# Order of the instructions on TensorE in a fused attention and expert-mixture layer: matmuls one step behind their producer, or directly after it

### What is the reference?

```python
h = ln(x)
Q = h @ W_Q.T; K = h @ W_K.T; invQ = Q @ W_inv.T; invK = K @ W_inv.T

def branch(Q, K, V, W, U, b):                      # K_experts = 8, R = 64
    xV = einsum('btd,kdr->btkr', Q, V)
    cum = cumsum(einsum('btd,kdr->btkr', K, W), axis=1)
    g = gelu(Q @ router_w1.T + router_b1)          # 1024 wide
    weights = softmax(g @ router_w2.T + router_b2 + expert_bias)   # 8 wide
    out = einsum('btkr,kdr->btd', xV * cum * weights[..., None], U) + weights @ b
    return out / arange(1, T + 1)[None, :, None]

fwd = branch(Q, K, V_fwd, W_fwd, U_fwd, b_fwd)
inv = branch(invQ, invK, W_inv_exp, V_inv, U_inv, b_inv)
return x + (fwd + 0.5 * inv) @ W_O.T
```

### Which lines change?

Three things are put in another order; the instructions themselves stay the same. The logits matmul of each group is added directly behind its Gelu. The softmax pieces of a branch follow its router stage directly, instead of being hooked into later stages, and each weight replication comes in its own chunk. The broadcast of the layernorm statistics of the next block comes ahead of `emit_out` instead of behind it.

```diff
--- before.py
+++ after.py
@@ -830,17 +830,9 @@
                    e.copy(dst[:, oc * SB:(oc + 1) * SB], b["f32"][:, 0:SB]),
                    reads=[bq["res"]], writes=[res[dkey]], tag=f"B_{nm}ev{s}_{oc}")
 
-    def emit_h(s, bs, wname, lgsb, lgkey, finish_prev=None):
+    def emit_h(s, bs, wname, lgsb, lgkey):
         wt, wres = wuse(s, wname)
         blg = take_bank(pin=True)
-
-        def lg_mm(jc, hb, hbr):
-            te(lambda e, b=blg, hb=hb, jc=jc:
-               e.matmul(b["f32"][0:8, 0:SB], R2Tb[:, jc * 8:(jc + 1) * 8], hb,
-                        start=(jc == 0), stop=(jc == NCH - 1)),
-               reads=[hbr, res["R2Tb"]], writes=[blg["res"]], tag=f"B{bs}_lg{s}_{jc}")
-
-        pend = None
         for jc in range(NCH):
             bh = take_bank()
             mm_group([(bh["f32"][:, 0:SB], wt[:, c * D + jc * 128: c * D + (jc + 1) * 128],
@@ -851,20 +843,13 @@
             ae(lambda e, b=bh, hb=hb, jc=jc:
                e.activation(hb, b["f32"][:, 0:SB], AF.Gelu, bias=r1bS[:, jc:jc + 1]),
                reads=[bh["res"], res["r1bS"]], writes=[hbr], tag=f"B{bs}_hev{s}_{jc}")
-            if jc == 0 and finish_prev is not None:
-                finish_prev()
-            if pend is not None:
-                lg_mm(*pend)
-            pend = (jc, hb, hbr)
-
-        def finish():
-            lg_mm(*pend)
-            ve(lambda e, b=blg, lgsb=lgsb:
-               e.tensor_scalar_add(lgsb, b["f32"][0:8, 0:SB], bias2),
-               reads=[blg["res"], res["bias2"]], writes=[res[lgkey]],
-               tag=f"B{bs}_lgev{s}")
-            unpin(blg)
-        return finish
+            te(lambda e, b=blg, hb=hb, jc=jc:
+               e.matmul(b["f32"][0:8, 0:SB], R2Tb[:, jc * 8:(jc + 1) * 8], hb,
+                        start=(jc == 0), stop=(jc == NCH - 1)),
+               reads=[hbr, res["R2Tb"]], writes=[blg["res"]], tag=f"B{bs}_lg{s}_{jc}")
+        ve(lambda e, b=blg, lgsb=lgsb: e.tensor_scalar_add(lgsb, b["f32"][0:8, 0:SB], bias2),
+           reads=[blg["res"], res["bias2"]], writes=[res[lgkey]], tag=f"B{bs}_lgev{s}")
+        unpin(blg)
 
     def emit_smx_pre(s, bs, lgsb, lgkey, wts, wtsk):
         btA = take_bank(pin=True)
@@ -915,20 +900,6 @@
            reads=[btB["res"]], writes=[res[wfmk]], tag=f"B{bs}_wfm{s}")
 
     def emit_ywxv(s, bs, Vp, Vpk, Wp, Wpk, carry, carryk, hook=None):
-        P2, P2k = (P2F, "P2F") if bs == "F" else (P2I, "P2I")
-
-        def wrep_p2(kc):
-            bwr = take_bank()
-            mm_group([(bwr["f32"][:, 0:SB], EselB[:, kc * 128:(kc + 1) * 128],
-                       wfmF if bs == "F" else wfmI)],
-                     bwr, reads=[res["EselB"], res["wfmF" if bs == "F" else "wfmI"]],
-                     tag=f"B{bs}_wrep{s}_{kc}")
-            ve(lambda e, b=bwr, kc=kc:
-               e.tensor_mul(rch(P2, kc), rch(cumS, kc), b["f32"][:, 0:SB]),
-               reads=[res["cumS"], bwr["res"]], writes=[res[P2k]],
-               tag=f"B{bs}_p2{s}_{kc}")
-
-        pend_kc = None
         for kc in range(NKRCH):
             byw = take_bank()
             mm_group([(byw["f32"][:, 0:SB],
@@ -955,10 +926,15 @@
             ve(lambda e, b=bxv, kc=kc: e.tensor_tensor(rch(cumS, kc), rch(cumS, kc),
                                                        b["f32"][:, 0:SB], ALU.mult),
                reads=[bxv["res"]], writes=[res["cumS"]], tag=f"B{bs}_p1{s}_{kc}")
-            if pend_kc is not None:
-                wrep_p2(pend_kc)
-            pend_kc = kc
-        wrep_p2(pend_kc)
+            bwr = take_bank()
+            mm_group([(bwr["f32"][:, 0:SB], EselB[:, kc * 128:(kc + 1) * 128], wfmF if bs == "F" else wfmI)],
+                     bwr, reads=[res["EselB"], res["wfmF" if bs == "F" else "wfmI"]],
+                     tag=f"B{bs}_wrep{s}_{kc}")
+            P2, P2k = (P2F, "P2F") if bs == "F" else (P2I, "P2I")
+            ve(lambda e, b=bwr, kc=kc, P2=P2:
+               e.tensor_mul(rch(P2, kc), rch(cumS, kc), b["f32"][:, 0:SB]),
+               reads=[res["cumS"], bwr["res"]], writes=[res[P2k]],
+               tag=f"B{bs}_p2{s}_{kc}")
 
     def emit_out(s):
         wt, wres = wuse(s, "UFUI")
@@ -1015,32 +991,29 @@
         if s + 1 < NSB:
             emit_load(s + 1, extra=(fence1 if s + 1 == 1 else ()))
             emit_proj(s + 1)
-        finF = emit_h(s, "F", "R1T", lgsbF, "lgsbF")
+        emit_h(s, "F", "R1T", lgsbF, "lgsbF")
+        emit_smx_pre(s, "F", lgsbF, "lgsbF", wtsBF, "wtsBF")
         wstream(s, "UFUI")
         wstream(s, "WOT")
-        finI = emit_h(s, "I", "R1TI", lgsbI, "lgsbI",
-                      finish_prev=lambda s=s, f=finF:
-                      (f(), emit_smx_pre(s, "F", lgsbF, "lgsbF",
-                                         wtsBF, "wtsBF")))
+        emit_h(s, "I", "R1TI", lgsbI, "lgsbI")
+        emit_smx_pre(s, "I", lgsbI, "lgsbI", wtsBI, "wtsBI")
         emit_smx_mid(s, "F", wtsBF, "wtsBF")
         if s + 1 < NSB:
             wstream(s + 1, "WQT")
         emit_ywxv(s, "F", Vfb, "Vfb", Wfb, "Wfb", carryF, "carryF",
-                  hook=lambda s=s, f=finI:
-                  (f(),
-                   emit_smx_pre(s, "I", lgsbI, "lgsbI", wtsBI, "wtsBI"),
-                   emit_smx_mid(s, "I", wtsBI, "wtsBI"),
-                   emit_smx_back(s, "F", wfmF, "wfmF", wtsBF, "wtsBF")))
+                  hook=lambda s=s: (emit_smx_back(s, "F", wfmF, "wfmF",
+                                                  wtsBF, "wtsBF"),
+                                    emit_smx_mid(s, "I", wtsBI, "wtsBI")))
         emit_ywxv(s, "I", Vixb, "Vixb", Wiyb, "Wiyb", carryI, "carryI",
                   hook=lambda s=s: emit_smx_back(s, "I", wfmI, "wfmI",
                                                  wtsBI, "wtsBI"))
         if s + 1 < NSB:
             emit_stats_head(s + 1)
             emit_stats_tail(s + 1)
+            emit_stats_bcast(s + 1)
         emit_out(s)
         if s + 1 < NSB:
             wstream(s + 1, "WKT")
-            emit_stats_bcast(s + 1)
         emit_wo(s)
         if s + 1 < NSB:
             wstream(s + 1, "R1T")
```

### Where does the old version spend its time?

How to read it: one execution, slowest core, us unless ns; L and a number is a source line. 1 busy time by engine, 2 the same in 40 slices (tenths; PEclk the granted TensorE clock), 3 DMA queues, 4 the chain that set the end, 5 groups by cost and what they waited for, 6 DMA issues and landing times.

```text
span 1552.5 us, 16780 instructions; the slowest of 8 cores (1534.0 to 1552.5 us)
## 1 busy us (share of the span) xinstructions
PE 1327.7 (86%) x5496; PEld 512.8 (33%) x5496; DVE 445.9 (29%) x756; ACT 417.2 (27%) x523; POOL 45.8 (3%) x90
## 2 busy tenths in 40 slices
PE   1496776429899989998998899899988999999897
PEld 0142222104333333433343334333433343334332
DVE  0002333241153115312431343143314321540151
ACT  2235542123221322132312231213222222213201
POOL 0010000000000000000000000000000000000000
PEclk9697887659999999999999999999999999999999
DMA  8647667663202720352044205510631162116101
GB/s 190 129 133 221 170 166 211 145 215 136 108 1 83 243 109 0 123 203 108 1 163 163 109 1 179 201 55 7 235 138 55 54 226 100 55 54 217 55 0 55
DMA packets 35970, 186.93 MB, mean 120 GB/s; under 512 B 2152, under 2 KB 2176, under 8 KB 27056
## 3 DMA queue, kind: packets, MB, share of 16 engines
q0 software_dynamic: 10928, 135.52, 28.0%
q1 hardware_dynamic: 24960, 50.33, 9.7%
HBM read 172.31 MB, written 31.46 MB: 131 GB/s over the span
## 4 chain that ended last, share of the span: by engine, by line
PE 67%; DMA 21%; DVE 5%; issue 3%; ACT 3%; DVEq 0%; ACTq 0%; SPq 0%; POOLq 0%
PE pb L344 63%; DMA outT<-ybuf 6%; DMA ybuf<-xT 6%; DMA xt<-xT 3%; PE pb L839 3%; DMA wsA<-WQT 1%; DMA wsB<-WKT 1%; DMA wsA<-WOT 1%; DVE ybuf L760 1%; PE pb L910 1%; DMA scr_WQT<-wsA 1%; PE pb L873 1%; DVE cumS L939 1%; ACT L852 1%; DMA wsB<-Uf 1%
## 5 line engine op out<-in xcount | busy, mean ns | idle before, releaser
L344 PE MATMUL pb<-Qfm,wsC 128*128 128x512 bf16 x512 | 128.5, 399 | 18.7 <-DVE ybuf L760 18.7
L852 ACT ACTIVATE hsb<-pb,r1bS 128x512 bf16<-128x512 f32 x128 | 87.3, 687 | 193.5 <-PE pb L344 189.9
L344 PE MATMUL pb<-Qfm,wsA 128*128 128x512 bf16 x512 | 130.2, 400 | 0.0
L344 PE MATMUL pb<-yb,wsA 128*128 128x512 bf16 x512 | 114.0, 384 | 7.6 <-DVE yb L815 7.6
L344 PE MATMUL pb<-ff,wsC 128*128 128x512 bf16 x512 | 113.3, 383 | 1.0 <-ACT ff L983 1.0
L344 PE MATMUL pb<-yb,wsB 128*128 128x512 bf16 x512 | 111.8, 379 | 0.0
L760 DVE TENSOR_TENSOR ybuf<-ybuf,pb 128x512 f32<-128x512 f32 x64 | 44.0, 687 | 216.0 <-DMA ybuf<-xT 179.6
L830 ACT CAST Qfm<-pb 128x512 bf16<-128x512 f32 x64 | 37.4, 585 | 199.2 <-PE pb L344 199.2
L809 DVE TENSOR_TENSOR lntmp<-ybuf,pb 128x4096 bf16<-128x4096 f32 x8 | 35.4, 4422 | 145.7 <-PE pb L344 145.7
L344 PEld LDWEIGHTS pb<-Qfm,wsC 128*128 128x128 bf16 x512 | 47.6, 101 | 87.0 <-issue 44.5
L344 PEld LDWEIGHTS pb<-yb,wsA 128*128 128x128 bf16 x512 | 50.5, 99 | 71.0 <-issue 12.1
(11 more groups left out here) (220 smaller groups left out, 1327.8 us busy)
## 6 DMA issues: line engine op xcount, KB each, us to landing
xt<-xT SPq DMA_DIRECT2D x8, 2048.0 KB, 15.1
ybuf<-xT SPq DMA_DIRECT2D x8, 2048.0 KB, 14.8
wsA<-scr_WQT POOLq DMA_DIRECT2D x8, 2048.0 KB, 8.1
wsB<-scr_WKT POOLq DMA_DIRECT2D x8, 2048.0 KB, 8.1
wsC<-scr_R1T POOLq DMA_DIRECT2D x8, 2048.0 KB, 9.9
wsA<-scr_R1TI POOLq DMA_DIRECT2D x8, 2048.0 KB, 10.3
wsB<-scr_UFUI POOLq DMA_DIRECT2D x8, 2048.0 KB, 8.3
wsC<-scr_WOT POOLq DMA_DIRECT2D x8, 2048.0 KB, 8.1
```

The lines of the kernel that those rows point to most:

```text
L344: insts.append(eng.matmul(o, l, r, start=(i == 0), stop=(i == n - 1)))
L852: e.activation(hb, b["f32"][:, 0:SB], AF.Gelu, bias=r1bS[:, jc:jc + 1]),
```

### How fast was the old version?

| | before |
|---|---|
| device time, median of 2 runs | 1558.21 us (1551.2 to 1565.22) |
| profiled execution, its own time | 1554.06 us |
| its span on the slowest core | 1552.5 us |
| TensorE matmul busy | 1327.7 us (86%) |
| VectorE busy | 445.9 us (29%) |
| ScalarE busy | 417.2 us (27%) |
| mean granted TensorE clock, cores 0 to 7 | 0.924 to 0.931 |
| TensorE waits for the logits of branch I / F | 20.3 us / 8.0 us, 8 times each |
| TensorE waits for the Gelu tile (logits matmul) | 3.4 us, 7 times |

### What did the forecast say?

The prediction took the kernel to be bound by TensorE's nearly back-to-back in-order queue. Its terms, 133 + 38 + 13 - 13 = 171 us on 1558, gave a forecast of 1730 us, range 1690 to 1840.

### What happened to the run time?

New time over old: 1.1546, so slower.

The kernel after takes 1800.81 us at the median of its runs (1779.05 to 1947.99), the kernel before 1555.69 us beside it. The ratio is 1.1546, 95% interval 1.1495 to 1.1597: slower by 240 us (0.1546 x 1555.69), with 232 to 248 us as the interval. The longest times of both kernels come from runs in which one die had a lower clock; the ratios in this document leave such runs out, the medians do not.

A forecast was written before the change was run, and what follows sets the result against it.

The forecast's parts named there:

- Gelu term: Router stages: each logits matmul waits for its own Gelu, starting 1.04 us later in 128 groups, 133 us lost.
- broadcast term: Statistics broadcast ahead of output projection: 3.4 us wait plus some 2 us slow clock in seven blocks, 38 us lost.
- Weight replication 13 us lost: Weight replication waits for the 0.57 us copy of the weights: about 0.8 us twice per block, 13 us lost.
- logits of branch I 13 us saved: Second branch's logits no longer held behind the VectorE scan: wait from 2.67 us to about 1, 13 us saved.
- The fear of a clock that stays at 1.2 GHz through the router stages: Router stages, a third idle: TensorE's clock might fall from 2.4 to 1.2 GHz, putting the time well above the sum.

### Why was the prediction right, and which of its terms were off?

**The main cause of the slowdown is the wait for the Gelu.** With each logits matmul directly behind its Gelu, TensorE's in-order queue stands still until ScalarE is through: 128 waits and 148.7 us, against 7 waits and 3.4 us before. With that order alone the kernel took 1695.4 us, 137 us over before; with only the lag put back into the changed kernel (for all but the last group of each router stage) it took 1619.84 us, 169 us less than the changed kernel by the ratios (1.0455 against 1.1546). When three more matmuls were queued ahead of each logits matmul, the period of a group fell from 3.30 to 2.65 us, just the 0.65 us that three matmuls last, and the kernel took 1696.96 us. So the cost is the part of the Gelu that no queued work covers. The prediction (slower, 1730 us, 1690 to 1840) named this mechanism and gave 171 us; 240 came. The Gelu term and the broadcast term were too small, and the cost of the parts together was missing.

**Gelu term, 1.04 us per group and 133 us: a little short.** This term let each logits matmul start 1.04 us later, at the end of its Gelu plus the signal. The period grew from 2.14 to 3.30 us, 1.16 us. The signal was taken to need 0.12 us; the logits matmul starts 0.25 us after the end of the Gelu. 128 x 1.16 = 148 us. A term was also missing: the first Gelu of a block loads its table first, and the lag had hidden this too, but for the 3.4 us of wait that the kernel before had there.

The timeline of the changed kernel at the head of a router stage:

```profile
1288.48 2.35 PE L344 MATMUL pb<-Qfm,wsC 128*128 128x512 bf16 x8 [3.80 <-DVE ybuf L760]
1290.92 1.28 ACT L844 ACT_TABLE_LOAD   x1 [7.23 <-PE pb L344]
1292.21 0.69 ACT L844 ACTIVATE hsb<-pb,r1bS 128x512 bf16<-128x512 f32 x1
...
1293.04 0.59 PE L847 MATMUL pb<-hsb,R2Tb 128*8 128x512 bf16 x1 [2.21 <-ACT hsb L844]
```

The wait is 2.21 us here, 1.12 us more than the 1.09 us of the others; eight times makes 9 us. The Trainium skill, page "ScalarE: Activation LUTs", section "What ACT_TABLE_LOAD costs", gives about 1283 ns for a table load and about 1380 ns more for a drain. The trace agrees on the load (8 of them, 1283 ns each). The drain doesn't show: ScalarE was idle before these loads, but before the loads for the exponential its last Gelu had ended only 0.02 us earlier, and in both cases the activation starts 0.01 us after the end of the load.

**Broadcast term, 3.4 us of wait and 2 us of clock in 7 blocks, 38 us: mis-sized.** Moving the broadcast of the statistics ahead of the output projection alone cost 60 us (1614.15 us). The wait was right: 3.64 us, 25 us over 7 blocks. The clock was not. The broadcast's own float32 matmuls and the first groups of the output projection ran at 1.2 GHz: in the changed kernel 68 us at half clock in that stretch against 1 before (68 us too with the move alone), which loses 34 us, nearly 5 a block where 2 were given. And the broadcast matmuls had stood between the last eviction of the output projection and W_O; without them TensorE waits 1.0 us there in each block, 8.1 us in all against 1.0 (7.9 us with the move alone). 25 + 34 + 7 = 66 us, of which about 5 came back in other stages, in the router above all.

These rows show TensorE alone in six stretches of the changed kernel (stretch, its length, busy us, instructions, granted clock, share of DMA, GB/s): the head and the rest of the router stage of branch F, then of branch I, then the broadcast with the head of the output projection, and the rest of that:

```profile
1288.48:1298.29 9.81, 6.56 (x19) 0.65 0.29 124
1298.29:1317.79 19.50, 12.95 (x55) 1.00 0.00 0
1319.15:1324.53 5.38, 3.94 (x12) 0.68 0.86 353
1324.53:1347.81 23.28, 15.46 (x64) 1.00 0.00 1
1214.60:1222.29 7.69, 7.69 (x14) 0.56 0.00 0
1222.29:1240.00 17.71, 17.71 (x71) 1.00 0.00 1
```

The clock is low in the three stretches that follow a break in the steady work (a wait of 3.80 us; a wait of 0.99 us with four transposes of 8 columns behind it; a wait of 3.64 us) and full in the steady rest.

**Weight replication 13 us lost, logits of branch I 13 us saved: right for the waits.** The replications wait 7.3 + 6.5 = 13.8 us; the wait for branch I's logits fell from 20.3 to 8.0 us. With this part alone, and the last logits matmul of each stage behind its Gelu, the kernel took 1567.94 us, 8 us more by the ratio. The last logits matmuls of the 16 router stages alone make 16 x 1.16 = 19 us of loss; against it stood a gain that the prediction did not have, 44 us at half clock against 76 before, which is 16 us.

**The terms were added, and they do not quite add.** The three parts, each changed alone in the kernel before, cost 137 (logits order) + 60 (broadcast) + 8 (softmax order) = 205 us, against 240 for all three (surplus 35, give or take 13). With only the broadcast put back into the changed kernel it took 1745.69 us, 188 us over before where the other two parts cost 145 alone, so the surplus lies between the logits order and the softmax order. Two parts of it can be seen. With the logits order alone, TensorE had 104 waits for a Gelu, because the transposes of branch F's logits covered the first one of branch I; with all parts it had 128, of which the softmax order alone explains 16. That leaves 8 waits, 9 us. And the changed kernel worked 157 us at half clock, where the kernel before had 76 and the changes of the three parts taken singly would make that 101: half of the difference, 28 us, is lost. The gain in clock that the softmax order had by itself is gone beside the logits order. The 9 and the 28 us together, 37 us, are the surplus within its uncertainty. Why the clock falls more often with both orders changed is not shown.

**The fear of a clock that stays at 1.2 GHz through the router stages did not come true.** The prediction put its upper bound at 1840 us for this case. The steady groups kept the full clock. So it is partly luck that the measured time, about 1800 us, lies in the range: the room left for this case was filled by the broadcast, the longer signal and table load, and the clock losses at the heads of the stages.

### What carries over to other kernels?

On an engine that runs in order, a small dependent instruction costs the whole latency of its producer, not its own length: here 0.38 us of matmul cost 1.16 us more each, 128 times. Put it behind enough independent work to cover producer and signal (here, by an estimate from the wait of 1.09 us, five or six matmuls of 0.216 us; with three, 0.44 us of wait was left, and the eight of the kernel before left none in the steady groups), and look for what the lag hides besides, such as a table load or a last eviction. When a wait of a few us is added to a busy TensorE, add to its price the half speed of what stands right behind it; and when several such orders change together, expect their clock losses not to be additive.

### What did the runs show that was not expected?

- TensorE idle for 1.09 us in every 3.30 us kept the granted clock at 1.00 over 19.50 us; the stretch from 1319.15 us, which follows a wait of 0.99 us and begins with four transposes of 8 columns, had 0.68.
- Half-clock time is not a fixed price per wait: 35 us in the router stages before, 29 with the logits order alone, 22 with the softmax order alone, 47 with all parts changed, 58 with the logits and softmax orders changed and the broadcast in its old place.
- From the end of a Gelu on ScalarE to the start of the logits matmul that waits for it went 0.25 us in the steady groups (0.14 us in the first group of the stage above, where the clock was low), with the weights of that matmul loaded only after the signal (1304.55 us).
- A switch of ScalarE's table cost its 1283 ns and no more: from the end of the last Gelu to the start of the exponential went 1.31 us.
- With the logits matmul three matmuls in, 112 x 0.65 = 73 us were expected and 96 us came: with part of each wait covered, less time ran at half clock (120 us against 157), also in stages whose order was not changed. What ties the two together there is not shown.
